# A two-layer cross-attention and feed-forward kernel: written-out step lists for each engine in place of a staged loop

## The chip, the cores and the metric

The kernel runs on all eight cores of one Trainium2 chip. The metric is the device time in microseconds of the slowest core. Each core takes 512 of the 4096 rows of `x`; the context and the weights are the same on the four cores of a batch. Everything is computed in float32: a product of two matrices is made of three TensorE passes over a high and a low part of each operand (`split_matmul`, L91), or of plain float32 matmuls.

## The reference, cut to what matters

```python
x = x + xattn0(layernorm(x), ctx)   # 16 heads of 32: softmax(q k^T / sqrt(32)) v, then Wo
x = x + ffn0(layernorm(x))          # y = relu(x W_fc^T)^2 W_proj^T (2048 wide); five spike steps on y
x = x + xattn1(layernorm(x), ctx)   # one head of 512, biases on q, k, v
x = x + ffn1(layernorm(x))          # x CB^T * (SCB / 127) + bias
```

`x` is (2, 2048, 512), the context (2, 154, 256).

## The kernel before

A core's 512 rows are four row tiles (t = 0 to 3) of 128. Five engines work side by side, each strictly through its own list of steps, and wait for each other on semaphores: TensorE (PE), VectorE (DVE), ScalarE (ACT), GpSimd (POOL) and SyncE (SP), which issues the loads.

**Front.** Each row tile is normalised (`norm_stats`, `norm_moments`, POOL's `inverse_std`, `norm_apply`), turned by PE (`transpose_rows`, L896) and split by ACT (`rows_hi`, L484) and DVE (`rows_lo`, L638). Keys of head group 0, then the queries of group 0 in two halves (`first_product`, L924) follow; `first_queries_hi` (ACT, L491) and `first_queries_lo` (DVE, L646) split them.

**First attention.** Sixteen steps s = 4 g + t, for head group g (four heads) and row tile t. Step s goes through `scores` (PE, six matmuls, L981), `maxima` (DVE, L702), `exponents` (ACT, L527, four heads), `reciprocal` (DVE, L745) and `normalise` (POOL, L417 and L418). Two slots of scores in PSUM alternate, so `scores(s)` waits for the exponents of s - 2. When four tiles of a group are there, PE turns the weights in five blocks (`transpose_probs`, L992), DVE copies each (`probs_copy`, L710) and `values` multiplies them (L1002, L1005). Around this lie the next group's queries (`q_part`, four parts of three matmuls), the values of the context (`values_of_first` L957, `values_of_rests` L963), the keys and values of the second attention (`keys1` L1030, `values1` L1041) and, at the end, `output_product`, sixteen parts of three matmuls.

**Transition.** Behind the last output products come the residual and the second norm per tile, four turns (L896), `folded` (two halves of 16 matmuls, L1054) and the first two blocks of the hidden layer, in halves of the rows. Hidden block 2 is the first that runs over all rows; it waits for the square of block 0.

**Feed-forward and tail.** Sixteen hidden blocks alternate with projections; the second attention and the last product run over row tiles in an order that was already written out by hand (`TAIL_PE` and its three fellows).

**Weights.** 44 tiles of weights go through a ring of seven raw buffers: SP loads tile j when POOL has finished tile j - 7 (`load_weight`, L328); ACT copies the high part (`weight_hi`, L480), POOL subtracts (`weight_lo`, L373). Tiles 0 to 3 are the query weights, 4 to 7 the output weights.

What sets the order before: in the first attention each engine has a loop over s with conditions, whose placement comes from constants:

```python
Q_PARTS = [((), (0,), (1, 2), (3,))] + [((0,), (1, 2), (3,), ())] * (NG - 2)
QUERIES_AT = [3, 3, 3] + [None] * DRAIN
WEIGHTS_AT = {2: 2, 4: 3, 5: 4, 6: 5, 7: 6, 8: 7}
PT_AT = (5, 6, 6, 7, 7)
PV_AT = 8
```

So ACT splits the queries of group g + 1 at step 4 g + 3, directly ahead of that step's exponents, and starts weight tiles 2 to 7 at steps 2 to 8.

Of the kernel before, what the change touches and what calls it, by code (L numbers as in the profile page):

```python
# [51 lines left out]
for _f in range(NF):  # L52
# [15 lines left out]
TAIL_ACT = [("turn_c", 0), ("softmax", 0), ("turn_c", 1), ("turn_p", 0), ("turn_c", 2), ("softmax", 1), ("turn_p", 1),
            ("softmax", 2), ("turn_c", 3), ("turn_p", 2), ("turn_d", 0), ("softmax", 3), ("turn_p", 3), ("turn_d", 1),
            ("turn_d", 2), ("turn_d", 3)]  # L70
TAIL_DVE = [("neurons", 0, 0), ("neurons", 0, 1), ("neurons", 0, 2), ("stats_c", 0), ("neurons", 1, 0), ("apply_c", 0),
            ("neurons", 1, 1), ("neurons", 1, 2), ("turn_c", 0), ("stats_c", 1), ("neurons", 2, 0), ("apply_c", 1),
            ("neurons", 2, 1), ("softmax", 0), ("neurons", 2, 2), ("turn_c", 1), ("stats_c", 2), ("neurons", 3, 0),
            ("apply_c", 2), ("turn_p", 0), ("neurons", 3, 1), ("softmax", 1), ("neurons", 3, 2), ("turn_c", 2),
            ("stats_c", 3), ("middle", 0), ("turn_p", 1), ("apply_c", 3), ("softmax", 2), ("stats_d", 0),
            ("turn_c", 3), ("middle", 1), ("apply_d", 0), ("turn_p", 2), ("softmax", 3), ("stats_d", 1), ("turn_d", 0),
            ("middle", 2), ("apply_d", 1), ("turn_p", 3), ("stats_d", 2), ("apply_d", 2), ("turn_d", 1), ("middle", 3),
            ("stats_d", 3), ("turn_d", 2), ("apply_d", 3), ("finish", 0), ("finish", 1), ("turn_d", 3), ("finish", 2),
            ("finish", 3)]
# [59 lines left out]
def cross_attention_ffn_twice(nc, ctx, dram, out):  # L139
# [81 lines left out]
    tr_filled, tr_hi_done, tr_done = sem("tr_filled"), sem("tr_hi_done"), sem("tr_done")  # L221

# [76 lines left out]
    def blocks_at(s):  # L299

        return [(g, b) for g in range(NG) for b in range(NB) if T * g + PT_AT[b] == s]

    def values_group(s):

        return next((g for g in range(NG) if T * g + PV_AT == s), None)
# [62 lines left out]
    def _(pool):  # L368
# [57 lines left out]
        for s in range(STEPS + 1):  # L426
            if s >= 1:
                normalise(s - 1)
            if s in WEIGHTS_AT:
                weight_lo(WEIGHTS_AT[s])  # L430
        values1_lo(0)
        for j in range(KT + NG, KT + NG + 2):
            weight_lo(j)
        for t in range(T):
            inverse_std("b", t)
        values1_lo(1)
        for j in range(KT + NG + 2, len(WEIGHTS) - KT):
            weight_lo(j)

        def linear_weights(_):  # L440

            pool.wait_ge(rows_loaded["scb"], 16)
            nc.gpsimd.tensor_scalar(scb_rows[:], scb_rows[:], 1.0 / 127.0, None, ALU.mult).then_inc(scb_divided, 1)
            pool.wait_ge(rows_loaded["bias"], 16)
            nc.gpsimd.tensor_scalar(bias_rows[:], bias_rows[:], float(LIF_STEPS), None, ALU.mult).then_inc(bias_scaled, 1)
            pool.wait_ge(scb_divided, 1)
            for j in range(len(WEIGHTS) - KT, len(WEIGHTS)):
                pool.wait_ge(raw_loaded[j % RAW_RING], 16 * (j // RAW_RING + 1))
                nc.gpsimd.tensor_tensor(raw[:, j % RAW_RING], raw[:, j % RAW_RING], scb_rows[:], ALU.mult
                                        ).then_inc(cb_scaled, 1)  # L450
# [10 lines left out]
        parts = {"weights": linear_weights, "rstd_c": lambda t: inverse_std("c", t),  # L461
                 "rstd_d": lambda t: inverse_std("d", t), "bias": add_bias}
        for kind, t in TAIL_POOL:
            parts[kind](t)

    @block.scalar
    def _(act):
# [26 lines left out]
        def keys_hi(part):  # L494

            act.wait_ge(k_filled, part + 1)
            if part == 0:
                act.wait_ge(head_step, GH + 1)
            for two in range(2):
                nc.scalar.activation(keys_of(k_hi, part)[:, :, two], key_bank(part).rearrange("p (g n) -> p g n", n=CTX),  # L500
                                     ACT.Copy, scale=head_scale[:, two:two + 1]).then_inc(k_hi_done, 1)
# [37 lines left out]

        for s in range(STEPS + DRAIN):  # L540
            g, t = divmod(s, T)
            if t == QUERIES_AT[g]:
                product_hi(q_filled, g + 3, q_hi[:, (g + 1) % 2], psum_q[:], q_hi_done)
            if (done := values_group(s - 1)) is not None:
                product_hi(pv_done, done + 1, o_hi[:, done], psum_o[:], o_hi_done)
            if s < STEPS:
                exponents(s)
            if s == 0:
                first_queries_hi(1)
            if s == 1:  # L550
                keys_hi(1)
            if s == 3:
                values_copy()
            if s in WEIGHTS_AT:
                weight_hi(WEIGHTS_AT[s])
            if s == STEPS + 1:
                values1_hi(0)
                weight_hi(KT + NG)
            if s == STEPS + 2:
                weight_hi(KT + NG + 1)  # L560
        product_hi(pv_done, NG, o_hi[:, NG - 1], psum_o[:], o_hi_done)
        folded_hi(0)
        rows_hi(("b", 0), 0)
        rows_hi(("b", 1), 1)
        folded_hi(1)
        rows_hi(("b", 2), 2)
        rows_hi(("b", 3), 3)
        values1_hi(1)
        weight_hi(KT + NG + 2)
        weight_hi(KT + NG + 3)  # L570

        following, end = KT + NG + 4, len(WEIGHTS) - KT
        for f in range(NF):
# [4 lines left out]
            if following < end:  # L578
                weight_hi(following)
# [5 lines left out]
            for j in range(following + 1, min(following + count_here, end)):  # L585
                weight_hi(j)
            following = min(following + count_here, end)
        assert following == end
        for j in range(len(WEIGHTS) - KT, len(WEIGHTS)):
            weight_hi(j)  # L590
# [294 lines left out]
    def _(pe):  # L885
# [172 lines left out]
        for s in range(STEPS + DRAIN):  # L1058
# [6 lines left out]
            if s == 1:  # L1065
                keys(1)
# [171 lines left out]
```

## Time and profile before

| | us |
|---|---|
| median of 3 runs | 219.88 (219.64 to 220.22) |
| the profiled execution, its own time | 219.22 |
| its span on the slowest core (core 1) | 217.7 |
| span of the fastest core (core 2) | 215.5 |
| PE busy on core 1 | 201.0, 92% of the span |
| DVE, ACT, POOL busy | 132.7, 90.1, 111.0 |

The profile is one execution. Its time stands 1.5 above the span of its slowest core, and 0.66 below the median of the runs. The ends of PE's matmuls are modelled and overlap the next one's start, so lengths of PE work are best read from one start to the next.

### The profile page before, as it was taken

The numbers are of one execution on the slowest core, as the hardware profiler recorded it, in microseconds if no ns is written. First come the engines' busy times: TensorE is split into PE (matmuls) and PEld (weight loads), VectorE is DVE, ScalarE is ACT, GpSimd is POOL, SyncE is SP. The second block draws the span as 40 slices with busy tenths as digits, with TensorE's granted clock in tenths as the row PEclk, the third lists the DMA queues.
The fourth block names the chain that finished last, engine by engine and source line by source line (L and its number), as shares of the span: only waits on it lengthen the run. The fifth ranks groups of instructions, "written<-read, shape, count | busy, mean of one in ns | idle before, by whom it ended". The sixth has DMA issues, their size and how long they took to land.

```text
span 217.7 us, 3864 instructions; the slowest of 8 cores (215.5 to 217.7 us)
## 1 busy us (share of the span) xinstructions
PE 201.0 (92%) x1084; PEld 156.4 (72%) x1084; DVE 132.7 (61%) x252; ACT 90.1 (41%) x252; POOL 111.0 (51%) x133
## 2 busy tenths in 40 slices
PE   7579996997999997999999999999999999999785
PEld 7467564373838756888888888887788888887564
DVE  3693567367874249827754553337657787978752
ACT  2346788667543011655754544454460012222210
POOL 2543559945456003489876774449956111114450
PEclk9999999699999999999999999999999999999999
DMA  6997013308501100036575655530000000000022
GB/s 132 263 317 190 2 48 98 99 0 217 218 3 40 58 0 3 0 88 155 178 160 148 148 145 125 164 98 2 3 0 0 0 3 0 2 2 3 0 96 96
DMA packets 11172, 17.97 MB, mean 83 GB/s; under 512 B 1296, under 2 KB 4240, under 8 KB 11024
## 3 DMA queue, kind: packets, MB, share of 16 engines
q1 hardware_dynamic: 11152, 17.73, 30.0%
q8 instruction: 9, 0.15, 0.3%
q14 instruction: 11, 0.09, 0.1%
HBM read 16.68 MB, written 1.05 MB: 81 GB/s over the span
## 4 chain that ended last, share of the span: by engine, by line
PE 75%; DVE 9%; issue 6%; ACT 3%; POOL 3%; DMA 3%; SPq 0%; DVEq 0%; POOLq 0%; ACTq 0%
PE psum_rows L93 10%; PE psum_rows L94 10%; PE psum_rows L95 10%; PE psum_q L93 6%; PE psum_q L95 5%; PE psum_q L94 5%; PE psum_o L93 4%; PE psum_o L95 3%; PE psum_o L94 3%; PE psum_rows L981 3%; DMA x_rows<-x 3%; ACT exps L527 2%; PE psum_tr L992 2%; PE psum_o L1002 2%; DVE stats L620 2%
## 5 line engine op out<-in xcount | busy, mean ns | idle before, releaser
L379 POOL TENSOR_SCALAR var_eps<-mean_var 128x1 f32<-128x1 f32 x16 | 3.9, 246 | 49.6 <-DVE mean_var L625 49.6
L527 ACT ACTIVATE exps<-psum_rows,minus_max 128x154 f32<-128x154 f32 x64 | 24.1, 393 | 12.1 <-DVE minus_max L702 11.2
L373 POOL TENSOR_TENSOR fc_lo<-raw,fc_hi 128x512 fp32r<-128x512 f32 x16 | 21.8, 1372 | 10.2 <-ACT fc_hi L480 10.1
L417 POOL TENSOR_TENSOR probs<-exps,inv_sum 128x512 f32<-128x512 f32 x16 | 16.6, 1040 | 17.9 <-DVE inv_sum L745 17.9
L93 PE MATMUL psum_rows<-pr_hi,h_hi 128*128 128x512 f32 x64 | 25.2, 394 | 0.0
L94 PE MATMUL psum_rows<-pr_lo,h_hi 128*128 128x512 f32 x64 | 25.0, 391 | 0.0
L95 PE MATMUL psum_rows<-pr_hi,h_lo 128*128 128x512 f32 x64 | 24.9, 390 | 0.0
L373 POOL TENSOR_TENSOR pr_lo<-raw,pr_hi 128x512 fp32r<-128x512 f32 x16 | 21.5, 1348 | 6.5 <-ACT pr_hi L480 6.5
L646 DVE TENSOR_TENSOR h_lo<-hidden_rows,h_hi 128x512 fp32r<-128x512 f32 x16 | 15.0, 936 | 14.1 <-ACT h_hi L583 14.1
L702 DVE TENSOR_REDUCE minus_max<-psum_rows 128x4 f32<-128x616 f32 x16 | 12.7, 797 | 10.1 <-PE psum_rows L981 9.7
L710 DVE COPY pt<-psum_tr 128x512 f32<-128x512 f32 (+1 forms) x20 | 13.0, 683 | 6.9 <-PE psum_tr L992 6.9
L832 DVE SCALAR_TENSOR_TENSOR x_rows<-psum_rows,x_rows 128x256 f32<-128x256 f32 x40 | 14.1, 417 | 3.5 <-PE psum_rows L95 3.3
L594 ACT CAST xt_hi<-psum_tr 128x512 fp32r<-128x512 f32 x8 | 4.7, 586 | 26.3 <-PE psum_tr L1150 26.3
L583 ACT CAST h_hi<-hidden_rows 128x512 fp32r<-128x512 f32 x16 | 9.9, 621 | 12.1 <-DVE hidden_rows L814 12.1
L95 PEld LDWEIGHTS psum_rows<-pr_hi,h_lo 128*128 128x128 f32 x64 | 12.0, 188 | 2.6
L93 PEld LDWEIGHTS psum_rows<-pr_hi,h_hi 128*128 128x128 f32 x64 | 12.0, 188 | 2.6
L93 PE MATMUL psum_o<-xt_hi,fc_hi 128*128 128x512 f32 (+1 forms) x36 | 13.5, 375 | 0.4 <-DVE hidden_rows L814 0.4
L94 PEld LDWEIGHTS psum_rows<-pr_lo,h_hi 128*128 128x128 f32 x64 | 12.0, 188 | 2.5
L93 PE MATMUL psum_q<-xt_hi,fc_hi 128*128 128x512 f32 (+1 forms) x36 | 13.4, 372 | 0.2 <-DVE hidden_rows L814 0.2
L814 DVE SCALAR_TENSOR_TENSOR hidden_rows<-psum_o,hidden_rows 128x512 f32<-128x512 f32 x8 | 5.5, 688 | 12.9 <-ACT hidden_rows L577 12.9
L94 PE MATMUL psum_q<-xt_lo,fc_hi 128*128 128x512 f32 (+1 forms) x36 | 13.3, 370 | 0.0
L95 PE MATMUL psum_o<-xt_hi,fc_lo 128*128 128x512 f32 (+1 forms) x36 | 13.3, 370 | 0.0
(184 smaller groups left out, 525.0 us busy)
## 6 DMA issues: line engine op xcount, KB each, us to landing
raw<-weights SPq DMA_DIRECT2D x44, 256.0 KB, 2.9
x_rows<-x SPq DMA_DIRECT2D x4, 256.0 KB, 4.2
wv_sb<-wv SPq DMA_DIRECT2D x2, 512.0 KB, 8.0
wq_sb<-wq SPq DMA_DIRECT2D x1, 1024.0 KB, 9.5
out<-x_rows SPq DMA_DIRECT2D x3, 256.0 KB, 2.1
wk_sb<-wk SPq DMA_DIRECT2D x1, 512.0 KB, 5.4
wk_sb<-wk SPq DMA_DIRECT2D x1, 384.0 KB, 7.8
bv_rows<-bv SPq DMA_DIRECT2D x1, 256.0 KB, 6.6
```

The lines of the kernel that those rows point to most:

```text
L93: nc.tensor.matmul(out, stat[0], mov[0], start=start, stop=False)
L94: nc.tensor.matmul(out, stat[0], mov[1], start=False, stop=False)
L95: return nc.tensor.matmul(out, stat[1], mov[0], start=False, stop=stop)
L373: nc.gpsimd.tensor_tensor(lo, raw[:, j % RAW_RING], hi.bitcast(F32), ALU.subtract).then_inc(w_lo_done, 1)
L417: nc.gpsimd.tensor_tensor(first, tile[:, :, 0:P], scale.to_broadcast([P, GH, P]), ALU.mult)
L527: ins = nc.scalar.activation(exps[:, s % 2, h * CTX:(h + 1) * CTX], score_slot(s)[:, h // 2, (h % 2) * CTX:(h % 2 + 1) * CTX], ACT.Exp, bi ...
L583: nc.scalar.copy(h_hi[:, f % HELD], hidden_rows[:, f % 3]).then_inc(h_hi_done, 1)
L646: nc.vector.tensor_tensor(to, source, hi.bitcast(F32), ALU.subtract).then_inc(done, 1)
L702: nc.vector.tensor_reduce(minus_max[:, s], score_slot(s).rearrange("p a (h c) -> p a h c", h=2), AX_X, ALU.max, negate=True).then_inc(max_ ...
L710: nc.vector.tensor_copy(pt[0:SIZE[b], (NB * g + b) % PT_RING], bank(turn)[0:SIZE[b]]).then_inc(tr_done, 1)
L832: nc.vector.scalar_tensor_tensor(out=x_rows[:, t, cols], in0=psum_rows[:, t, cols], scalar=thresholds[n], in1=x_rows[:, t, cols], op0=ALU. ...
L981: mm = nc.tensor.matmul(score_slot(s)[:, two], q[half, g % 2, rows], k[half, g].rearrange("p a n -> p (a n)"), start=(step == 0), stop=(st ...
```

## The change

The loops and the four tail lists are replaced by one list for each of PE, ACT, DVE and POOL, which names every step from the first to the last. SP's program is not touched. Some steps are cut finer (`keys_hi`, `keys_lo`, `neurons`, `keys1` on DVE, `output_product`, `hidden`, `linear`), and waits that the old order implied are written out. Behind the first column tiles of the second layer of the feed-forward (the first projections) the order is the old one.

```diff
+ORDER_PE = [("warm", 12), ("turn", "a", 0), ("warm", 2), ("turn", "a", 1), ("warm", 2), ("keys", 0), ("turn", "a", 2),
+    ("first", 0, (0, 1)), ("first", 0, (2,)), ("turn", "a", 3), ("keys", 1, 1), ("keys", 1, 0), ("scores", 0),
+    ("keys", 1, 2), ("scores", 1), ("first", 1, (0, 1, 2)), ("q", 1, 0), ("q", 1, 1), ("scores", 2), ("q", 1, 2),
+    ("q", 1, 3), ("scores", 3), ("values_rests",), ("scores", 4), ("q", 2, 0), ("q", 2, 1), ("scores", 5), ("q", 2, 2),
+    ("q", 2, 3), ("scores", 6), ("turn_probs", 0, 0), ("values_first",), ("turn_probs", 0, 1), ("scores", 7),
+    ("turn_probs", 0, 2), ("q", 3, 0), ("q", 3, 1), ("scores", 8), ("turn_probs", 0, 3), ("q", 3, 2), ("scores", 9),
+    ("q", 3, 3), ("turn_probs", 0, 4), ("scores", 10), ("turn_probs", 1, 0), ("turn_probs", 1, 1), ("values_of", 0),
...
+    ("out", 3, 2), ("out", 2, 2), ("out", 2, 3), ("out", 3, 3), ("turn", "b", 0), ("folded", 0), ("turn", "b", 1),
+    ("folded", 1), ("turn", "b", 2), ("hidden", 1, 0, 0), ("turn", "b", 3), ("hidden", 1, 1, 0), ("hidden", 0, 0, 0),
+    ("hidden", 0, 1, 0), ("hidden", 0, 2, 0), ("hidden", 0, 3, 0), ("hidden", 1, 2, 0), ("hidden", 0, 0, 1),
+    ("hidden", 0, 1, 1), ("hidden", 0, 2, 1), ("hidden", 0, 3, 1), ("hidden", 1, 3, 0), ("hidden", 1, 0, 1),
+    ("hidden", 1, 1, 1), ("hidden", 1, 2, 1), ("hidden", 1, 3, 1), ("hidden", 2, 0), ("hidden", 2, 1), ("hidden", 2, 2),
...
+ORDER_ACT = [("table",), ("rows_hi", "a", 0), ("rows_hi", "a", 1), ("w_hi", 0), ("keys_hi", 0, 0), ("w_hi", 1),
+    ("keys_hi", 0, 1), ("rows_hi", "a", 2), ("w_hi", 2), ("first_q_hi", 0), ("rows_hi", "a", 3), ("w_hi", 3),
+    ("w_hi", 4), ("w_hi", 5), ("exp", 0), ("first_q_hi", 1), ("keys_hi", 1, 0), ("keys_hi", 1, 1), ("exp", 1),
+    ("q_hi", 1), ("exp", 2), ("exp", 3), ("exp", 4), ("exp", 5), ("q_hi", 2), ("w_hi", 6), ("exp", 6), ("exp", 7),
+    ("v_copy",), ("exp", 8), ("q_hi", 3), ("exp", 9), ("exp", 10), ("o_hi", 0), ("exp", 11), ("exp", 12), ("w_hi", 7),
...
+ORDER_DVE = [("stats", "a", 0), ("moments", "a", 0), ("stats", "a", 1), ("moments", "a", 1), ("stats", "a", 2),
+    ("stats", "a", 3), ("apply", "a", 0), ("moments", "a", 2), ("apply", "a", 1), ("moments", "a", 3),
+    ("rows_lo", "a", 0), ("apply", "a", 2), ("rows_lo", "a", 1), ("apply", "a", 3), ("rows_lo", "a", 2),
+    ("keys_lo", 0, 0), ("keys_lo", 0, 1), ("first_q_lo", 0), ("rows_lo", "a", 3), ("max", 0), ("max", 1), ("inv", 0),
+    ("first_q_lo", 1), ("max", 2), ("keys_lo", 1, 0), ("keys_lo", 1, 1), ("inv", 1), ("q_lo", 1), ("max", 3), ("inv", 2),
+    ("rests",), ("max", 4), ("inv", 3), ("max", 5), ("inv", 4), ("max", 6), ("inv", 5), ("pt", 0, 0), ("q_lo", 2),
...
+    ("pt", 3, 4), ("o_lo", 3), ("residual1", 0), ("stats", "b", 0), ("moments", "b", 0), ("residual1", 1),
+    ("stats", "b", 1), ("apply", "b", 0), ("residual1", 2), ("moments", "b", 1), ("stats", "b", 2), ("residual1", 3),
...
+ORDER_POOL = [("rstd", "a", 0), ("rstd", "a", 1), ("rstd", "a", 2), ("rstd", "a", 3), ("w_lo", 0), ("w_lo", 1),
+    ("w_lo", 2), ("w_lo", 3), ("w_lo", 4), ("w_lo", 5), ("copy_rests",), ("norm", 0), ("norm", 1), ("norm", 2),
+    ("norm", 3), ("norm", 4), ("norm", 5), ("w_lo", 6), ("norm", 6), ("norm", 7), ("norm", 8), ("norm", 9), ("norm", 10),
+    ("norm", 11), ("norm", 12), ("norm", 13), ("norm", 14), ("norm", 15), ("w_lo", 7), ("v1_lo", 0), ("w_lo", 8),
```

The waits that change with it are few: `claim` on PE waits for the copy of the turn two places back; the parts of `q_part`, `scores(1)` and the later keys wait for the splits of the rows; `output_product` waits for its own group's weight instead of the last one.

## Rows read from the trace of the kernel before

**Rows 1.** Spans of two cores, with the mean granted TensorE clock.

```profile
core 0: 216.2 us, clock 1.000
core 1: 217.7 us, clock 0.992
```

**Rows 2.** Core 1 by stretch: busy time of each engine, clock, DMA.

```profile
14.90:59.98 45.08, 41.38 (x253) 26.96 (x253) 27.78 (x55) 30.98 (x135) 27.48 (x35) 0.96 0.41 116
59.98:82.20 22.22, 21.97 (x107) 13.95 (x106) 10.74 (x20) 4.79 (x17) 6.87 (x9) 1.00 0.08 25
82.20:96.78 14.58, 12.57 (x98) 11.61 (x96) 9.89 (x21) 6.04 (x12) 7.82 (x12) 1.00 0.09 20
```

**Rows 3.** Timeline, PE, 35 to 44 us: start, duration, what [idle before, releaser].

```profile
35.16 1.18 PE L992 MATMUL psum_tr<-ident,probs 128*128 128x128 f32 x8
38.31 0.41 PE L981 MATMUL psum_rows<-k_hi,q_hi 64*128 64x308 f32 x2 [1.97 <-DVE q_lo L646]
...
38.94 0.79 PE L93 MATMUL psum_q<-xt_hi,wq_hi 128*128 128x512 f32 x1
...
43.41 0.41 PE L981 MATMUL psum_rows<-k_hi,q_hi 64*128 64x308 f32 x2
```

**Rows 4.** The same steps on core 0.

```profile
38.41 0.41 PE L981 MATMUL psum_rows<-k_hi,q_hi 64*128 64x308 f32 x2 [1.96 <-DVE q_lo L646]
...
41.97 0.41 PE L981 MATMUL psum_rows<-k_hi,q_hi 64*128 64x308 f32 x2
```

**Rows 5.** Timeline, DVE, ahead of that wait.

```profile
37.37 0.69 DVE L646 TENSOR_TENSOR q_lo<-psum_q,q_hi 128x512 fp32r<-128x512 f32 x1 [0.82 <-ACT q_hi L491]
```

**Rows 6.** Timeline, PE, 49 to 61 us.

```profile
49.09 1.17 PE L992 MATMUL psum_tr<-ident,probs 128*128 128x128 f32 x8
51.11 0.42 PE L981 MATMUL psum_rows<-k_hi,q_hi 64*128 64x308 f32 x2 [0.85 <-DVE q_lo L646]
...
52.20 0.64 PE L1002 MATMUL psum_o<-pt,v_sb 128*32 128x512 f32 x4 [0.39 <-DVE pt L710]
...
59.97 1.09 PE L992 MATMUL psum_tr<-ident,probs 128*128 128x128 f32 x8
60.90 1.88 PE L1041 MATMUL psum_q<-wv_sb,ctx_sb 128*77 128x512 f32 x4
```

**Rows 7.** Timeline, PE, first scores.

```profile
14.90 0.41 PE L981 MATMUL psum_rows<-k_hi,q_hi 64*128 64x308 f32 x2 [0.81 <-DVE q_lo L646]
...
15.95 0.36 PE L924 MATMUL psum_o<-xt_hi,wq_hi 128*128 128x256 f32 x1 [0.36 <-DVE xt_lo L638]
```

**Rows 8.** Timeline, PE, the transition.

```profile
82.20 2.26 PE L1054 MATMUL psum_q<-k_t,wq_sb 128*128 128x154 f32 x16
85.19 0.63 PE L896 MATMUL psum_tr<-ident,xn 128*128 128x128 f32 x4 [0.74 <-DVE xn L633]
...
86.89 2.27 PE L1054 MATMUL psum_o<-k_t,wq_sb 128*128 128x154 f32 x16
88.99 0.60 PE L896 MATMUL psum_tr<-ident,xn 128*128 128x128 f32 x4
...
96.78 0.48 PE L93 MATMUL psum_o<-xt_hi,fc_hi 128*128 128x512 f32 x1 [0.36 <-DVE hidden_rows L814]
```

**Rows 9.** Timeline, DVE, the front.

```profile
6.06 0.55 DVE L633 TENSOR_SCALAR xn<-x_rows,mean_var,rstd 128x512 f32<-128x512 f32 x1 [0.32 <-POOL rstd L382]
7.59 0.69 DVE L620 BATCH_NORM_STATS2 stats<-x_rows 128x6 f32<-128x512 f32 x1 [0.98 <-DMA x_rows<-x]
```

**Rows 10.** Timeline, ACT, the front.

```profile
13.75 0.37 ACT L491 CAST q_hi<-psum_q 128x256 fp32r<-128x256 f32 x1 [0.55 <-PE psum_q L924]
...
16.59 0.39 ACT L527 ACTIVATE exps<-psum_rows,minus_max 128x154 f32<-128x154 f32 x1 [1.30 <-DVE minus_max L702]
```

**Rows 11.** Loads of weight tiles 2 to 5 (L328): issue duration in ns, starts, landing.

```profile
L328 SPq DMA_DIRECT2D raw<-weights x4: 786/1129/1724, 7.1 to 10.9; - x4
...
DMA to landing us min/median/max: 8.0/8.4/8.8
```

More of the change, by code:

```diff
@@ L68 @@
[L68 to L79, printed above, removed]
@@ L297, in score_slot, with evicted, copied @@
         return psum_rows[:, 2 * (s % 2):2 * (s % 2) + 2, 0:2 * CTX]
[L299 to L305, printed above, removed]
+    def evicted(turn):
+        if turn in COPIED_BY_ACT:
+            return pt_by_act, COPIED_BY_ACT.index(turn) + 1
+        return tr_done, DVE_TURNS.index(turn) + 1
+    def copied(engine, g):
+        for b in range(NB):
+            engine.wait_ge(*evicted(("p", g, b)))
     def tile_of_keys(b):
@@ L459, in add_bias @@
             nc.gpsimd.tensor_tensor(x_rows[:, t], x_rows[:, t], bias_rows[:], ALU.add).then_inc(biased, 1)
[L461 to L464, printed above, removed]
+        parts = {"rstd": inverse_std, "w_lo": weight_lo, "copy_rests": copy_rests, "norm": normalise, "v1_lo": values1_lo,
+                 "divide_scb": divide_scb, "bias_x5": bias_times_steps, "scale_cb": scale_cb, "bias": add_bias}
+        for kind, *which in ORDER_POOL:
+            parts[kind](*which)
     @block.scalar
@@ L491, in product_hi, with keys_hi @@
             nc.scalar.copy(to, source).then_inc(done, 1)
-        def keys_hi(part):
+        def keys_hi(part, two):
             act.wait_ge(k_filled, part + 1)
@@ L538, in folded_hi, with relu @@
                        folded_bank(r)[:, 0:2 * CTX].rearrange("p (a n) -> p a n", a=2), m_hi_done)
[L540 to L573, printed above, removed]
+        def relu(f):
             act.wait_ge(fc_filled, f + 1)
@@ L583, in _ @@
             nc.scalar.copy(h_hi[:, f % HELD], hidden_rows[:, f % 3]).then_inc(h_hi_done, 1)
-            count_here = 3 if 1 < f < NF - HELD - 1 else 2
[L585 to L590, printed above, removed]
         def turn_hi(n, t, to, view):
@@ L810, in residual_times_steps, with square @@
             nc.vector.tensor_scalar(x_rows[:, t], x_rows[:, t], float(LIF_STEPS), None, ALU.mult).then_inc(x1_scaled, 1)
-        for f in range(NF):
+        def square(f):
             dve.wait_ge(relu_done, f + 1)
@@ new lines, in _ @@
+        parts = {"stats": statistics, "moments": norm_moments,
+                 "apply": lambda n, t: norm_apply(n, t, xd if n == "d" else xn), "rows_lo": lambda n, t: rows_lo((n, t), t),
+                 "keys_lo": keys_lo, "first_q_lo": first_queries_lo, "q_lo": queries_lo, "max": maxima, "inv": reciprocal,
+                 "pt": probs_copy, "rests": values_of_rests, "o_lo": outputs_lo, "keys1": keys1, "bv_x5": bv_times_steps,
+                 "values1": values1, "residual1": residual1, "m_lo": folded_lo, "square": square, "h_lo": hidden_lo,
+                 "query_bias": query_bias_step, "x1_x5": residual_times_steps, "neurons": neurons,
+                 "turn_c": lambda t: turn_rows("c", t), "softmax": softmax, "turn_p": turn_p, "inv1": reciprocal1,
+                 "middle": middle, "turn_d": lambda t: turn_rows("d", t), "finish": finish}
@@ L884, in _ @@
+        for kind, *which in ORDER_DVE:
+            parts[kind](*which)
     @block.tensor
@@ L1113, in hidden @@
                 mm.then_inc(fc_filled, 1)
         def project(f, t):
-            rows, slot = slice(t * P, (t + 1) * P), f % HELD
-            return split_matmul(nc, psum_rows[:, t], (h_hi[:, slot, rows], h_lo[:, slot, rows]),
-                                (pr_hi[:, slot], pr_lo[:, slot]), f == 0, f == NF - 1)
-        for half in range(2):
-            pe.wait_ge(tr_done, TURNS.index(("b", 2 * half + 1)) + 1)
-            for f in range(2):
-                hidden(f, slice(half * ROWS // 2, (half + 1) * ROWS // 2))
@@ L1201, in keep_busy @@
                 nc.tensor.matmul(psum_turn["d"][:, 0:P], ones[:], ones[:], start=True, stop=True)
-        parts = {"keep_busy": keep_busy, "project": project_held, "turn_c": lambda t: turn_rows("c", t, xn), "scores": scores1, "turn_p": turn_p,
-                 "values": values_out, "turn_d": lambda t: turn_rows("d", t, xd), "linear": linear}
-        for kind, t, *pieces in TAIL_PE:
-            parts[kind](t, *pieces)
+        parts = {"warm": warm, "turn": transpose_rows, "keys": keys, "first": first_product, "q": q_part,
+                 "values_first": values_of_first, "values_rests": values_of_rests, "scores": scores, "turn_probs": transpose_probs,
+                 "values_of": values, "out": output_product, "keys1": keys1, "values1": values1, "folded": folded,
+                 "hidden": hidden, "keep_busy": keep_busy, "project": project, "turn_c": lambda t: turn_rows("c", t, xn),
+                 "scores1": scores1, "turn_p": turn_p, "values": values_out, "turn_d": lambda t: turn_rows("d", t, xd),
+                 "linear": linear}
+        for kind, *which in ORDER_PE:
+            parts[kind](*which)
 def kernel(**inputs):
```

505 lines of the change are left out of this document (222 added, 283 removed), and 5 rows, old and new, of the table ORDER_DVE.

## The prediction

> **What bounds the kernel now.** I read the stretches first [rows 2]: they show which engine leaves no room. In the first attention (14.90 to 59.98, from the first scores to the end of the last) PE is busy 41.4 of 45.1 us, while DVE, ACT and POOL have 27.8, 31.0 and 27.5. From there to 82.20 PE is busy 21.97 of 22.22. In the transition it is busy 12.6 of 14.6. So PE's work, in its order, sets the pace, and what can be won is the time in which it stands or runs slowly. Next I went through PE's timeline for gaps and asked who ended each; the reader is to see five places.
>
> First scores: after the six matmuls at 14.90 PE goes on at 15.95, waiting for a split of rows [rows 7]. Scores 8: it waits 1.97 us by the profile for a split of the queries, `q_lo` [rows 3], which itself waited for ACT's `q_hi` [rows 5]. Right behind that wait the clock falls: from scores 8 to scores 9 core 1 takes 43.41 - 38.31 = 5.10 us, core 0, with the same steps and its clock whole, 41.97 - 38.41 = 3.56 [rows 3, 4]. Scores 12: another wait for `q_lo`, and one for a copy behind it [rows 6]. Transition: turns wait for `xn`, hidden block 2 waits for a square [rows 8]. The cores without the fall of the clock are 1.5 us shorter (216.2 against 217.7) [rows 1]; the metric sees the slower ones.
>
> **The change, part by part.** I measure PE's work from start to start, since ends overlap. Lengths that I need: six score matmuls 38.94 - 38.31 = 0.63 [rows 3]; eight turns 60.90 - 59.97 = 0.93 [rows 6]; sixteen of 128 x 154, 88.99 - 86.89 = 2.10 [rows 8].
>
> *Front: a loss.* DVE now takes the statistics of tiles 2 and 3 ahead of the first `apply`. It started `xn` of tile 0 at 6.06, but tile 2 of `x` landed only for 7.59 [rows 9]; with two statistics behind it (0.69 each, partly overlapped: about 1.2) `xn` starts at 8.8, 2.7 later. That alone would cost PE less, as it waited for later tiles too. What decides is ACT. Its list now has weight tile 2 ahead of `first_q_hi 0`, and tiles 3, 4, 5 ahead of exponents 0. Tiles 2 to 5 are issued at 7.1 to 10.9 and land 8.0 to 8.8 later [rows 11]: tile 2 up to 15.9, tile 5 at 18.9 or after. SP's program is the same, and none of these loads waits for a ring slot, so they land no earlier. With a copy of about 0.5, `first_q_hi 0` starts at 16.5 instead of 13.75 [rows 10]. From there to the first scores it was 14.90 - 13.75 = 1.15 [rows 7, 10], so scores 0 start at 17.65: **+2.7**. Exponents 0 would be ready 16.59 - 14.90 = 1.7 later, at 19.35 [rows 7, 10]; tile 5's copy ends at about 19.5 and holds them by little. Queued behind these copies on ACT are also the rows of tile 3 and, through exponents 0, the second half of the queries. POOL does tiles 2 to 5 (about 1.3 each) ahead of `norm 0`; tile 5 ends near 21.9, about when the first reciprocal is there (21.1), so that costs below 1 us in a chain with slack.
>
> The row says that exponents 0 started 0.89 after the start of a maximum of 0.80, with nothing else due. The Trainium skill (TensorE: Matmul & The Clock Gate, architectural detail in Part 1) says that ScalarE and VectorE take their queue strictly in order, PE alone may pull weight loads forward. By that rule the wait for tile 2 is paid in full (+2.7); if ACT could step over it, the front would cost almost nothing. This page speaks against the change, and I follow it.
>
> *First attention: the gain.* PE has room to absorb the late exponents 0: between scores 0 and scores 2 lie the last keys, scores 1, the second half of the first queries and two parts of the next ones, about 4.9 us, so scores 2 come at 22.5, and their queries are split at 22.3. I went through the four lists in this way up to scores 15, each step at the later of its place in the queue and its semaphores, with the delays of the rows. Result: no wait of PE above 0.3. The queries of a group are complete a step or more ahead of the scores that need them (`q_lo 2` ends near 34.5, scores 8 come near 37.5), the copies of a block lie two turns ahead, and the other engines' 28 to 31 us fit into PE's time [rows 2]. What goes away from the old 45.08 us:
> - first scores: 15.95 - 14.90 - 0.63 = 0.4 [rows 7];
> - ahead of scores 8: 38.31 - 35.16 - 0.93 = 2.2 [rows 3];
> - the fallen clock: 5.10 - 3.56 = 1.5 [rows 3, 4];
> - ahead of scores 12: 51.11 - 49.09 - 0.93 = 1.1, and behind them 52.20 - 51.11 - 0.63 = 0.5 [rows 6];
> - two thirds of the keys (8 matmuls of 128 x 154, half of 2.10) now lie ahead of scores 0, in the time in which PE waits for them anyhow: 1.05.
>
> Together **-6.8**: the stretch takes 38.3 us. Moving `values_first` from step 2 to step 6 and `values_of` by three steps costs PE nothing, it is the same work; it is what fills the places where PE stood. The new loads `wk1`, `wv1` are issued when the last queries are filled, six us earlier, and are needed about as much earlier.
>
> *Behind the last scores up to the last output product:* PE was full for 22.2 us [rows 2] and has the same work: **0**. The output weights are split in time: tile 7 waits behind the last `norm` on POOL, near 61, and is needed by the last group only, near 70. Raw tiles behind it are late by that but not needed before the transition.
>
> *Transition: a gain.* `folded` and the turns are interleaved, the output products end tile by tile, and the hidden blocks 0 and 1 are cut so that other work lies behind the end of block 0. Removed: ahead of the first turn 85.19 - 82.20 - 2.10 = 0.9; between the turns 86.89 - 85.19 - 0.93 = 0.8; in the last turns about 0.6; the wait for the square in front of block 2, 0.5 [rows 8]. I leave 0.1 of the last: **-2.7**; the 14.6 us become 11.9.
>
> *Behind it:* same order, same work, PE full, and POOL begins its weight tiles no later relative to PE: 0. SP's queue gets its slots earlier.
>
> Sum: +2.7 - 6.8 + 0 - 2.7 = -6.8. The profiled execution took 219.2, so it becomes 212.4; the median stands 0.7 above the profiled one, so the forecast is **213.1**. A difference of 0.3% (0.66 us) is about what a measurement of this kernel can tell from none.
>
> **The rivals.**
> *The clock falls elsewhere.* PE's warm-up stays at its place while its first turn moves by 2.7 us, and ahead of scores 0 it stands again. Before, a wait of 1.97 us was enough on core 1 and not on core 0 [rows 3, 4]. If the clock falls in the front, first products slow down but wait for ACT anyhow; if it falls behind scores 0, it costs the 1.54 of [rows 3, 4]: 214.6. The same page of the Trainium skill (Part 1) says the low clock is the default and activity releases it; by that rule a longer hole in the front makes such a fall likely, the trace leaves it open.
> *The stall moves.* With orders this tight, one copy or split ahead of its turn holds PE again for about 2.2 us, and the clock falls behind it as before (1.5): 213.1 + 3.7 = 216.8. For it: ACT and DVE would be at 31 of 38 us. Against: my walk finds a step of slack at each split.
> *The softmax chain keeps its pace.* If not PE but the chain of scores, maximum, exponents and norm set the 45 us, only the moved keys (1.05) and the transition (2.7) are won, the front lost: 2.7 - 1.05 - 2.7 = -1.05, so 218.8. Against it: PE busy 41.4 of 45.1 [rows 2].
> *Slower: the weights land late.* ACT stands for tiles 2 to 5 with every exponent behind it. Each us by which tile 5 lands later is a us on everything. Landing took 8.0 to 8.8 [rows 11]; twice 8.0 would put tile 5 at 26.9 and exponents 0 at 27.5, +8.0: 221.1. It is slower from 7.5 us of delay on. Against: the loads and their order are the same.
>
> **How the numbers follow.** Forecast 0.55, clock 0.14, moved stall 0.14, chain 0.10 (half of it within 0.3%), late weights 0.07 (0.01 of it within). So faster 0.88, same 0.06, slower 0.06. The range: low end, a front that costs about 1 instead of 2.7 where the waits overlap with what PE does, 211.4; high end takes in clock and moved stall, 216.9. That leaves out the chain, the weights and a little below.
>
> **What would show it.** Right: no wait above 0.5 of PE between scores 0 (at 17.65) and the last output product; scores 15 end at 56; hidden block 2 starts at 90.0 instead of 96.78; clock 1.00 behind 18 us; from there on the same distances as before. `first_q_hi` waits for a DMA, tile 2. Wrong: scores s waiting for exponents s - 2 at each step (the chain), a fall of the clock behind 18 us, turns waiting for copies, or hidden block 2 later than 92.

## The result and the profile after

The changed kernel takes 212.68 us, the median of 4 runs (212.54 to 213.34), against 220.05 of the kernel before beside it (219.64 to 220.44). The ratio is 0.967, interval [0.964, 0.970], so 7.4 us are gone; the forecast was 213.1, 6.8 less than 219.88. The profiled execution took 212.72, with a span of 211.2 against 217.7.

The page's head, its line of the granted clock and its chain of waits (PE is on it with 85%, so the sum of PE's work still decides):

```profile
span 211.2 us, 3996 instructions; the slowest of 8 cores (210.2 to 211.2 us)
PE 199.8 (95%) x1084; PEld 158.3 (75%) x1084; DVE 130.4 (62%) x252; ACT 89.9 (43%) x252; POOL 110.0 (52%) x133
PEclk9769999999999999999999999999999999999999
PE 85%; DMA 4%; SPq 4%; DVE 2%; issue 2%; ACT 1%; POOL 0%; DVEq 0%; POOLq 0%; ACTq 0%
```

The stretches on core 0, cut at the same events as [rows 2] (first scores, end of the last scores, first step of the transition, hidden block 2), with busy times of PE, weight loads, DVE, ACT, POOL, clock, DMA:

```profile
17.89:56.78 38.89, 38.36 (x245) 25.30 (x245) 26.85 (x55) 30.18 (x134) 24.33 (x33) 1.00 0.39 108
56.78:78.48 21.70, 21.70 (x106) 14.04 (x105) 12.99 (x25) 5.35 (x16) 9.75 (x11) 1.00 0.12 37
78.48:90.48 12.00, 11.92 (x98) 11.71 (x97) 7.92 (x17) 5.83 (x12) 7.68 (x10) 1.00 0.22 45
90.48:211.20 120.72, 115.09 (x568) 94.88 (x568) 72.91 (x133) 42.20 (x81) 59.92 (x56) 1.00 0.26 68
```

Against [rows 2]: the attention from 45.08 to 38.89, with PE busy for 38.36 of it; the drain from 22.22 to 21.70; the transition from 14.58 to 12.00; the rest took 217.7 - 96.78 = 120.9 and takes 120.7. Ahead of all this scores 0 slipped from 14.90 [rows 7] to 17.89. The sum is +3.0 - 6.2 - 0.5 - 2.6 - 0.2 = -6.5 us of span.

All of PE's waits (releaser: sum, count, mean):

```profile
PE psum_tr L877 <- DVE xn L671: 3.6, 1, 3.6
PE psum_tr L1072 <- DVE xt_lo L820: 1.5, 1, 1.5
PE psum_o L884 <- POOL ones L468: 1.4, 1, 1.4
PE psum_tr L1072 <- DVE xd L671: 1.1, 1, 1.1
PE psum_rows L959 <- DVE q_lo L684: 0.5, 1, 0.5
PE psum_q L171 <- DVE hidden_rows L788: 0.3, 1, 0.3
```

Two are in the front (3.6 and 1.4), two at the second layer's end (L1072, as before), and the one of 0.3 lies behind hidden block 2. Between scores 0 and hidden block 2 only the 0.5 is left; the waits of 1.97, 0.85 and 0.39 of [rows 3, 6] are gone.

PE's timeline: first product, scores 0, 2 and 15, then the transition as in [rows 8].

```profile
14.63 0.41 PE L909 MATMUL psum_q<-xt_hi,wq_hi 128*128 128x256 f32 x1
...
17.89 0.41 PE L959 MATMUL psum_rows<-k_hi,q_hi 64*128 64x308 f32 x2
...
23.43 0.41 PE L959 MATMUL psum_rows<-k_hi,q_hi 64*128 64x308 f32 x2 [0.48 <-DVE q_lo L684]
...
56.17 0.41 PE L959 MATMUL psum_rows<-k_hi,q_hi 64*128 64x308 f32 x2
...
78.48 0.63 PE L877 MATMUL psum_tr<-ident,xn 128*128 128x128 f32 x4
78.95 2.27 PE L1032 MATMUL psum_q<-k_t,wq_sb 128*128 128x154 f32 x16
81.49 2.27 PE L1032 MATMUL psum_o<-k_t,wq_sb 128*128 128x154 f32 x16
...
90.48 0.47 PE L171 MATMUL psum_o<-xt_hi,fc_hi 128*128 128x512 f32 x1
```

DVE's and ACT's timelines of the front on core 0; the second row of DVE is the maximum that exponents 0 need. `xn` starts at 8.78 instead of 6.06 [rows 9]; `first_q_hi 0` at 16.44 instead of 13.75 [rows 10], directly behind the copy of weight tile 2; exponents 0 stand behind the copies of tiles 3, 4 and 5.

```profile
8.78 0.53 DVE L671 TENSOR_SCALAR xn<-x_rows,mean_var,rstd 128x512 f32<-128x512 f32 x1
...
18.69 0.80 DVE L728 TENSOR_REDUCE minus_max<-psum_rows 128x4 f32<-128x616 f32 x1 [0.44 <-PE psum_rows L959]
```

```profile
15.83 0.64 ACT L547 CAST wq_hi<-raw 128x512 fp32r<-128x512 f32 x1
16.44 0.37 ACT L558 CAST q_hi<-psum_q 128x256 fp32r<-128x256 f32 x1
18.71 0.62 ACT L547 CAST wq_hi<-raw 128x512 fp32r<-128x512 f32 x1 [1.25 <-DMA raw<-weights]
19.65 1.25 ACT L547 CAST wo_hi<-raw 128x512 fp32r<-128x512 f32 x2 [0.32 <-DMA raw<-weights]
20.81 0.38 ACT L602 ACTIVATE exps<-psum_rows,minus_max 128x154 f32<-128x154 f32 x1
```

The maximum was ready at 19.49, but exponents 0 started at 20.81, when the copies ahead of them in the list were done. The Trainium skill (TensorE: Matmul & The Clock Gate, Part 1) says that ScalarE takes its queue strictly in order, and the trace agrees.

On core 0 the copy of tile 2 waited for no load: it stood behind the copy of row tile 2, which was late because PE was. On the other seven cores it did wait for its load, by 0.46 to 1.08 us. Core 4:

```profile
15.69 0.62 ACT L547 CAST wq_hi<-raw 128x512 fp32r<-128x512 f32 x1 [1.08 <-DMA raw<-weights]
```

The cores differ most in the front. On cores 0, 1, 3, 5 and 6 the clock fell in the front, between 8 and 14.7, for 3.4 us (6.8 on core 0); there the first product came at 13.6 to 14.6, on cores 2, 4 and 7 at 12.6 to 13.0. `first_q_hi 0` started at 16.0 to 16.75 on all, on seven of them behind tile 2, which landed at 15.4 to 16.2. Falls in the front therefore cost nearly nothing. Cores 1 and 5 have a second fall of 3.4 us near 197, at the second layer's end (clock 0.60 on core 1 between 196 and 200), where no core of the kernel before has one; core 0, the slowest, has none there. Spans and mean clocks of three cores:

```profile
core 0: 211.2 us, clock 0.984
core 1: 210.4 us, clock 0.984
core 2: 210.5 us, clock 1.000
```

### The profile page after: what moved, and what is told of

It reads as the page before. It is cut to its first block, busy times and chain, and to the rows that moved or that the text cites. A ratio compares the mean times of both kernels' runs of the same rounds, so it can differ in the third digit from the quotient of the medians.

```text
span 211.2 us, 3996 instructions; the slowest of 8 cores (210.2 to 211.2 us)
## 1 busy us (share of the span) xinstructions
PE 199.8 (95%) x1084; PEld 158.3 (75%) x1084; DVE 130.4 (62%) x252; ACT 89.9 (43%) x252; POOL 110.0 (52%) x133
## 4 chain that ended last, share of the span: by engine, by line
PE 85%; DMA 4%; SPq 4%; DVE 2%; issue 2%; ACT 1%; POOL 0%; DVEq 0%; POOLq 0%; ACTq 0%
PE psum_rows L171 11%; PE psum_rows L172 11%; PE psum_rows L173 11%; PE psum_q L171 6%; PE psum_q L172 6%; PE psum_q L173 6%; PE psum_tr L971 5%; DMA raw<-weights 4%; PE psum_rows L959 4%; PE psum_o L171 4%; PE psum_o L173 4%; PE psum_o L172 4%; PE psum_o L984 2%; SPq L410 2%; PE psum_o L981 2%
## 5 line engine op out<-in xcount | busy, mean ns | idle before, releaser
L455 POOL TENSOR_TENSOR fc_lo<-raw,fc_hi 128x512 fp32r<-128x512 f32 x16 | 22.1, 1388 | 14.3 <-ACT fc_hi L547 14.3
L602 ACT ACTIVATE exps<-psum_rows,minus_max 128x154 f32<-128x154 f32 x64 | 24.1, 394 | 6.8 <-DVE minus_max L728 6.8
L455 POOL TENSOR_TENSOR pr_lo<-raw,pr_hi 128x512 fp32r<-128x512 f32 x16 | 20.9, 1312 | 6.3 <-ACT pr_hi L547 6.3
L684 DVE TENSOR_TENSOR h_lo<-hidden_rows,h_hi 128x512 fp32r<-128x512 f32 x16 | 14.2, 885 | 15.9 <-ACT h_hi L625 15.9
L625 ACT CAST h_hi<-hidden_rows 128x512 fp32r<-128x512 f32 x16 | 9.9, 620 | 11.3 <-DVE hidden_rows L788 11.3
L171 PE MATMUL psum_q<-xt_hi,fc_hi 128*128 128x512 f32 (+1 forms) x36 | 13.6, 377 | 0.3 <-DVE hidden_rows L788 0.3
L171 PE MATMUL psum_o<-xt_hi,fc_hi 128*128 128x512 f32 (+1 forms) x36 | 13.5, 374 | 0.1
L602 ACT ACTIVATION_READ_ACCUMULATOR exps<-psum_rows,minus_max 128x1 f32 x64 | 13.4, 209 | 0.0
L172 PE MATMUL psum_q<-xt_lo,fc_hi 128*128 128x512 f32 (+1 forms) x36 | 13.3, 371 | 0.0
L173 PE MATMUL psum_o<-xt_hi,fc_lo 128*128 128x512 f32 (+1 forms) x36 | 13.3, 370 | 0.0
```

What stands on the lines that cost most here:

```text
L171: nc.tensor.matmul(out, stat[0], mov[0], start=start, stop=False)
L172: nc.tensor.matmul(out, stat[0], mov[1], start=False, stop=False)
L173: return nc.tensor.matmul(out, stat[1], mov[0], start=False, stop=stop)
L455: nc.gpsimd.tensor_tensor(lo, raw[:, j % RAW_RING], hi.bitcast(F32), ALU.subtract).then_inc(w_lo_done, 1)
L602: ins = nc.scalar.activation(exps[:, s % 2, h * CTX:(h + 1) * CTX], score_slot(s)[:, h // 2, (h % 2) * CTX:(h % 2 + 1) * CTX], ACT.Exp, bi ...
L625: nc.scalar.copy(h_hi[:, f % HELD], hidden_rows[:, f % 3]).then_inc(h_hi_done, 1)
```

## The experiments

The changed kernel was not run again beside them. Each has its ratio to the kernel before on the same chip, to be set against 0.967 [0.964, 0.970]; 0.001 is 0.22 us.

### The front: four lists of steps

**Weight copies back behind the exponents (ACT and POOL; tile 1 moves too).**

```
 ACT: ... ("rows_hi","a",2), ("first_q_hi",0), ("rows_hi","a",3), ("w_hi",1), ("exp",0),
      ("first_q_hi",1), ..., ("w_hi",2), ("exp",1), ("q_hi",1), ("w_hi",3), ("exp",2), ...
 POOL: ... ("norm",0), ("w_lo",2), ("norm",1), ("w_lo",3), ...
```

> Edit to the changed kernel: ACT copies weight tiles 2 to 5 behind exponents 0 to 4 instead of ahead of first_q_hi 0 and exponents 0; POOL's low parts move with them. DVE's front stays (statistics of tiles 2 and 3 ahead of the first apply). Theory (ACT waits for the landing of tiles 2 and 5, and that alone sets the front): on cores whose clock holds, first_q_hi 0 starts 1.8 us after the first product (12.6 to 13.0 in the trace of the changed kernel on cores 2, 4 and 7), so near 14.6 instead of 16.3, and scores 0 near 15.8 instead of 17.4; on cores whose clock falls in the front the first product starts at 13.6 to 14.6, so the gain there is 0 to 0.9. The slowest core decides: 0 to 1.0 us faster than the changed kernel (212.7), 211.7 to 212.7. Rival (DVE's late apply sets the front just as well, ACT's wait only covers it): no gain above 0.3 on any core.

Measured: 0.972 [0.969, 0.975], no gain. ACT no longer waits for a weight, but now the first product is what is late: 13.3 to 14.9, with the clock fallen in the front on all eight cores. Scores 0 come at 16.3 to 18.2. Core 6 is the slowest; PE also waits 0.9 us there for a load of `wk_sb` later on. Its ACT timeline, and its stretches 8 to 12 and 12 to 15 us (clock third from the end):

```profile
16.87 0.37 ACT L558 CAST q_hi<-psum_q 128x256 fp32r<-128x256 f32 x1 [0.94 <-PE psum_q L909]
```

```profile
8.00:12.00 4.00, 2.28 (x11) 2.31 (x12) 2.17 (x6) 0.59 (x1) 1.67 (x4) 0.57 1.13 311
12.00:15.00 3.00, 3.00 (x16) 2.98 (x14) 2.44 (x4) 1.56 (x4) 1.15 (x1) 0.50 0.95 293
```

At the lower of the two clock levels (0.50 is 1.2 GHz) PE is busy all of 12 to 15 us, and `q_hi` waits for PE.

**First `apply` and turns early again (DVE and PE).**

```
-("stats","a",2), ("stats","a",3), ("apply","a",0), ("moments","a",2), ("apply","a",1), ...
+("apply","a",0), ("stats","a",2), ("moments","a",2), ("apply","a",1), ("stats","a",3), ...
-PE: ("warm", 2), ("keys", 0), ("turn","a",2),
+PE: ("warm", 2), ("turn","a",2), ("keys", 0),
```

> Edit to the changed kernel: DVE's and PE's front as in the kernel before (apply of tile 0 ahead of the statistics of tiles 2 and 3, turn of tile 2 ahead of keys 0). ACT's list stays. Theory (ACT's wait for weight tile 2 sets the front): xn of tile 0 again near 6.1 us and no fall of the clock in the front, but first_q_hi 0 still at 16.0 to 16.7 and scores 0 still at 17.2 to 17.9; the time is that of the changed kernel, 212.7 within 0.4. Rival (the late apply is the loss): scores 0 near 15.5, 1.5 to 2.5 us faster, 210.2 to 211.2.

Measured: 0.979 [0.976, 0.982], 2.6 us **slower** than the changed kernel. The first product came at 11.4 to 12.0, and `first_q_hi` still at 15.6 to 17.2: ACT's wait for tile 2 is there. PE thus stands 2.0 to 3.2 us right ahead of scores 0. On six cores its clock fell behind that, at 17 to 24 us, in which PE has only useful work. Core 2, where it fell, and core 4, where it didn't:

```profile
17.66 0.63 PE L959 MATMUL psum_rows<-k_hi,q_hi 64*128 64x308 f32 x2 [2.86 <-DVE q_lo L684]
...
25.36 0.41 PE L959 MATMUL psum_rows<-k_hi,q_hi 64*128 64x308 f32 x2
```

```profile
16.75 0.41 PE L959 MATMUL psum_rows<-k_hi,q_hi 64*128 64x308 f32 x2 [1.97 <-DVE q_lo L684]
...
21.73 0.41 PE L959 MATMUL psum_rows<-k_hi,q_hi 64*128 64x308 f32 x2
```

The same matmuls from scores 0 to scores 2 take 7.70 us on one and 4.98 on the other. Cores 3 and 4, the two without that fall, have the shortest spans, 210.1 and 209.6.

**The same, with PE kept busy while it would stand.**

```
-PE: ("keys", 1, 0), ("scores", 0),
+PE: ("keys", 1, 0), ("warm", 9), ("scores", 0),
```

> e2 with nine warm-up steps of PE (about 2.4 us, results unused) ahead of scores 0, in the time in which PE stood for ACT's wait for weight tile 2. e2 was slower than the changed kernel, with the clock fallen between 17 and 24 us on six of eight cores. Theory (only the clock made e2 slower; the early apply gains nothing since ACT waits): no fall of the clock before the tail, scores 0 at 16.7 to 18.3 as in e2, scores 2 five us behind them, time that of the changed kernel within 0.5 us, 1.5 to 2.5 faster than e2. Rival (the early apply disturbs something else, such as the loads): as slow as e2.

Measured: 0.968 [0.965, 0.970], 2.5 us faster than without the filler. No core's clock fell ahead of the second layer's end; scores 0 at 16.4 to 17.9, scores 2 5.0 later. So the loss of the run above was the clock: useless matmuls in the hole win it back.

**More warm-up at the start.**

```
-ORDER_PE = [("warm", 12),
+ORDER_PE = [("warm", 23),
```

> Edit to the changed kernel: 23 warm-up steps instead of 12 at PE's start, so that PE stays busy until the first turn. Theory (the fall of the clock in the front, seen on five of eight cores, is hidden behind ACT's wait for weight tile 2): clock 1.00 behind 5 us on all cores, first product at 12.6 to 13.0 everywhere, but first_q_hi 0 unchanged at 16.0 to 16.7; time within 0.4 us of the changed kernel. Rival (the clock cost its price, 1.5 us, on the slowest core): 211.2 or less.

Measured: 0.974 [0.972, 0.977], some 1.5 us slower where no difference was expected. The front's falls are gone and the first product is at 13.0 to 13.6, with `first_q_hi` unchanged at 15.3 to 16.9. But on cores 0 and 2 the clock now fell behind scores 0, and scores 2 came at 24.5 and 24.1 against 21.4 to 22.8 on the others. Stretches of core 0:

```profile
12.00:19.00 7.00, 5.09 (x39) 4.29 (x38) 4.82 (x9) 4.91 (x12) 4.42 (x4) 1.00 1.02 290
19.20:22.50 3.30, 3.30 (x18) 2.69 (x17) 1.33 (x3) 1.71 (x9) 3.30 (x5) 0.50 0.88 223
```

**Both halves of the front undone.**

> Edits of e1 and e2 together: the whole front as cheap as in the kernel before. Theory: the front term of the prediction (+2.7 us) is given back, scores 0 near 15.0, scores 2 near 20.3; PE's work behind it is the same, so 2.0 to 2.7 us faster than the changed kernel, 210.0 to 210.7. Rival (the front is absorbed, since PE fills up behind it whatever the start, or the softmax chain takes over as the bound): scores 15 end at the same place within 0.5 us and the time stays above 212.0.

Measured: 210.56 us, 0.960 [0.957, 0.964], the fastest version here: 1.5 us under the changed kernel by the ratios, 2.1 by the spans (209.1 against 211.2). Scores 0 come at 14.6 to 15.9, scores 2 5.0 later, scores 15 start 38.1 behind scores 0, and no clock falls before the second layer's end. The two intervals do not touch, if only just (0.9637 against 0.9644). Core 5, PE and ACT:

```profile
15.93 0.41 PE L959 MATMUL psum_rows<-k_hi,q_hi 64*128 64x308 f32 x2 [0.32 <-DVE q_lo L684]
...
20.91 0.41 PE L959 MATMUL psum_rows<-k_hi,q_hi 64*128 64x308 f32 x2
```

```profile
14.21 0.37 ACT L558 CAST q_hi<-psum_q 128x256 fp32r<-128x256 f32 x1 [0.23 <-PE psum_q L909]
...
17.62 0.39 ACT L602 ACTIVATE exps<-psum_rows,minus_max 128x154 f32<-128x154 f32 x1 [1.87 <-DVE minus_max L728]
```

PE's hole ahead of scores 0 is 0.32 instead of 2.86, and the exponents wait for their maximum, not for a copy.

How much of the second bound is the late `apply` and how much the clock behind it is not settled by one run. The first products allow an estimate: 11.3 to 12.4 here, 13.0 to 13.6 with the late `apply` and a whole clock (more warm-up), 13.3 to 14.9 with both (copies back). So the late `apply` makes about 1.5 us and the clock up to 1.3. Weight copies back together with more warm-up was not run.

### The attention

**One split late again, in the new order.** It goes behind exponents 7; in the kernel before it stood directly ahead of them, so this is later than before.

```
-ACT: ("exp",5), ("q_hi",2), ("w_hi",6), ("exp",6), ("exp",7),
+ACT: ("exp",5), ("w_hi",6), ("exp",6), ("exp",7), ("q_hi",2),
-DVE: ("pt",0,0), ("q_lo",2), ("max",7), ("pt",0,1), ("inv",6), ("pt",0,2), ("max",8),
+DVE: ("pt",0,0), ("max",7), ("pt",0,1), ("inv",6), ("pt",0,2), ("q_lo",2), ("max",8),
```

> Edit to the changed kernel: ACT splits the queries of group 2 behind exponents 7 instead of behind exponents 5, and DVE follows behind copy 2 of the first block. Theory (PE's pace hangs on each split of queries coming ahead of its turn): PE stands about 2.3 us ahead of the first part of the queries of group 3 (near 37 us), nothing gives this back, so 2.3 us slower with the clock whole and up to 3.8 where it falls behind the gap: 214.6 to 216.5. Rival (there is slack in the chain of scores and PE catches up by rearranged waits): below 1 us slower.

Measured: 0.994 [0.992, 0.996], about 5.9 us more than the changed kernel, nearly all of its gain, and more than expected. Core 5, PE's timeline and two stretches:

```profile
41.33 0.77 PE L171 MATMUL psum_q<-xt_hi,wq_hi 128*128 128x512 f32 x1 [3.59 <-DVE q_lo L684]
```

```profile
37.70:41.30 3.60, 0.04 (x1) 0.01 (x1) 2.32 (x5) 2.55 (x10) 1.35 (x2) 0.82 0.29 73
41.30:44.10 2.80, 2.77 (x6) 1.81 (x6) 0.00 (x0) 0.00 (x0) 0.00 (x0) 0.50 0.03 6
```

PE stood 3.6 us, and behind it the clock fell on all eight cores, for 3.4 or 6.8 us. Scores 0 to scores 15 take 43.0 where it fell for 3.4, against 37.8 in the changed kernel: 3.6 of wait and 1.6 of clock. In the second stretch the other engines have nothing to do but wait for PE at 0.50.

**One split early, in the old order.** Only the queries' steps of the kernel before are moved:

```
-QUERIES_AT = [3, 3, 3] + [None] * DRAIN
+QUERIES_AT = [3, 2, 2] + [None] * DRAIN
```

> Edit to the kernel before, one number pair: QUERIES_AT is [3, 2, 2] instead of [3, 3, 3], so ACT and DVE split the queries of groups 2 and 3 one step earlier; all else is the kernel before. Theory (ahead of scores 8 2.2 us, fallen clock 1.5, ahead of scores 12 1.1): 3 to 4.8 us faster than the kernel before (219.9), 215.1 to 217. Rival (the softmax chain keeps the pace, other waits take the place): below 1 us faster.

Measured: 0.988 [0.985, 0.991], a gain of 2.6 by the ratio, below the 3 to 4.8 expected. The falls of the clock near 38 us, which five cores of the kernel before have, are gone (one core has one at 49.8). But where the clock was whole anyway, scores 0 to scores 15 went only from 42.9 to 41.9 us. Core 2, PE's waits between 14 and 60 us:

```profile
PE psum_tr L992 <- DVE pt L710: 1.4, 2, 0.7
PE psum_rows L981 <- DVE q_lo L646: 0.8, 1, 0.8
PE psum_o L1002 <- DVE pt L710: 0.7, 1, 0.7
```

Turns and value products now wait for DVE's copies. The new order reaches 37.8 to 38.1, since it also moves these.

**Values behind scores 3 instead of step 6** (`values_first` ahead of `values_rests`).

> Edit to the changed kernel: values_first (four float32 matmuls, 1.9 us of PE) behind scores 3 instead of behind the first turn of step 6. Theory (PE is full from scores 2 on, so only the sum of its work counts and the place of a filler costs nothing): within 0.4 us of the changed kernel, scores 15 at the same distance from scores 0 (38.1 us). Rival (fillers are needed where they stand: without it PE waits at step 6 for exponents 5 or for copies): up to 1.9 us slower, with a wait of PE between scores 6 and 8.

Measured: 0.972 [0.968, 0.975], scores 0 to scores 15 38.1 to 38.2, against 37.8 on the cores of the changed kernel without a wait there. So this place is worth about 0.3 us in the attention. The median lies 1.0 above the changed kernel by the ratios, but the intervals overlap, and the rest stays open.

### The transition

From the start of the very last matmul of the output products (0.2 to 0.3 ahead of the transition's first step, where that doesn't wait) to hidden block 2, on a core without a fall of the clock there, with the two orders that the change has there:

| output products | turns and `folded` | kernel | us | ratio |
|---|---|---|---|---|
| new | new | changed | 12.3 | 0.967 |
| new | old | first below | 13.5 | 0.972 [0.970, 0.974] |
| old | new | second | 14.3 | 0.984 [0.981, 0.988] |
| old | old | third | 14.8 | 0.982 [0.979, 0.985] |

The edits, first the transition, then the output products:

```
-("turn","b",0), ("folded",0), ("turn","b",1), ("folded",1), ("turn","b",2), ("hidden",1,0,0), ...
+("folded",0), ("turn","b",0), ("turn","b",1), ("folded",1), ("turn","b",2), ("turn","b",3), ("hidden",0,0,0), ...
 (ACT's rows_hi and m_hi, DVE's residual1, stats, apply in the old order as well)
...
-("out",0,1), ("out",0,2), ("out",0,3), ("out",1,2), ("out",1,3), ("out",3,2), ("out",2,2), ("out",2,3), ("out",3,3)
+("out",0,1), ("out",0,2), ("out",1,2), ("out",2,2), ("out",3,2), ("out",0,3), ("out",1,3), ("out",2,3), ("out",3,3)
```

> Edit to the changed kernel: the order from the last output product to hidden block 2 as in the kernel before on PE, ACT and DVE; the attention part and the front stay as changed. Theory (the transition's interleaving is worth 2.7 us by itself): 2.3 to 2.9 us slower than the changed kernel, 215.0 to 215.6, with waits for xn ahead of the first two turns and for the square ahead of hidden block 2. Rival (the gain there comes from output products that end tile by tile, which this keeps): below 1 us slower.

> Edit to the changed kernel: the output products behind values_of 3 in the order of the kernel before (group 2 of all row tiles, then group 3 of all), so that the four row tiles end one behind the other at the very end; the order of the transition behind them stays as changed. Theory (of the 2.5 us that the transition gained, e5 gave back only 1.2; the rest comes from output products that end tile by tile, so that residuals and norms of tiles 0 and 1 start earlier): from the last output product to hidden block 2 13.0 to 13.6 us instead of 12.3, 0.7 to 1.3 us slower than the changed kernel. Rival (the new transition covers the late residuals by itself): 12.3 again, within 0.3 us.

> Edits of e5 and e8 together: output products and transition as in the kernel before. Theory: all of the transition's gain is gone, 14.6 to 14.8 us from the last output product to hidden block 2 (12.3 in the changed kernel, 13.5 in e5), 2.3 to 2.6 us slower than the changed kernel. Rival (something outside both lists helped, such as copies of weights that ACT does earlier): 13.5 to 14.0.

PE's largest group of waits there in these three, in this order:

```profile
PE psum_tr L878 <- DVE xn L672: 0.5, 1, 0.5
```

```profile
PE psum_tr L877 <- DVE xn L671: 2.0, 1, 2.0
```

```profile
PE psum_tr L878 <- DVE xn L672: 1.6, 3, 0.7
```

The first came out at less than half of the loss expected, the second at more; the third as expected by this stretch and by the spans, and at 3.2 by the ratio. With both orders old the 14.8 us of before are back, so these two orders are the whole of the transition's gain. But it can't be divided into two fixed parts: the new outputs alone bring 1.3 (14.8 to 13.5), the new transition 1.2 on top of them and 0.5 without them. The new order asks for the first turn at once, and with the old outputs its rows of `xn` are not there: one wait of 2.0 instead of three of together 1.6. In the second kernel the clock also fell on one core, at 80.8, which took 16.0 there; the slowest spans are 212.3, 213.9 and 213.8 against 211.2, so by them the three cost 1.1, 2.7 and 2.6. By the ratios the last two lie 1.0 and 0.6 us above that, which stays open.

## Why the prediction was right

The total was right (213.1 against 212.68), and each term held within 0.6 us; the reasons were not all right. The closeness is partly luck: the gain by the spans was 6.5 for 6.8, with errors of both signs in the terms, and the profiled execution took 212.72 for 212.4. The 0.7 that were added for the median did not come again; the median lies at the profiled execution.

**Front, +2.7 forecast, +3.0 measured.** Scores 0 were put at 17.65 and came at 17.89; `xn` at 8.8 and came at 8.78; `first_q_hi 0` at 16.5 and came at 16.44. But "What decides is ACT", and "That alone would cost PE less", failed. On core 0, from which these times are, tile 2 was no longer waited for: PE's late work had delayed ACT, and PE was itself busy without a wait up to scores 0, whose `q_lo` was ready at 17.64. The sign named for it, `first_q_hi` behind a load, is there on the other seven cores. There were two bounds of nearly the same length: the copy of tile 2, and the late `apply` with the clock that falls behind it. Undoing the first gave nothing (0.972), undoing the second lost 2.6 (0.979), or nothing with the hole filled (0.968), undoing both gave back 1.5 (0.960), of 2.0 to 2.7 expected. The low end of the range rested on the waits overlapping; they did, and made no gain.

**Attention, -6.8 forecast, -6.2 measured.** That PE has room for all its work in 38.3 us held: 38.36 busy of 38.89. Of the 0.6 that are missing, 0.5 are the wait of scores 2 on core 0. The step that failed is "tile 5's copy ends at about 19.5 and holds them by little": the last copies began at 19.65, and exponents 0 started at 20.81 instead of 19.35, and the second half of the queries is behind them. This is the rival of the late weights in a small form, on one core; the other cores have 37.8 from scores 0 to scores 15. What the old stall was worth is shown by the early split in the old order: 2.6 back, but only 1.0 where the clock was whole anyway, so most of it is the clock. The rest of the gain needed the whole interleaving. What such a stall would cost in the new order is shown by the late split, about 5.9. The forecast's price for it, 2.2 + 1.5 = 3.7, was too low by 2.2, since this split is later than the old one, the wait is 3.6 there and the clock falls on all cores.

**Drain, 0 forecast, -0.5 measured.** [Rows 2] has 0.25 in which PE isn't busy; it is gone. The rest was not followed.

**Transition, -2.7 forecast, -2.6 measured.** The sum held, 12.00 for 11.9, and all of it comes from the two orders. The prediction took the gain from single waits and named three causes without dividing it among them; half of it needs only the output products' order (1.3), and the interleaved turns with the cut of blocks 0 and 1 bring 1.2 only on top of it.

**Behind it, 0 forecast, -0.2 measured.** But "clock 1.00 behind 18 us" failed on cores 1 and 5, with their fall near 197. From scores 0 to the end they take 193.2, the other cores 192.8 to 193.3, so it cost 0.4 us at most.

**The rivals.** The clock did fall elsewhere, on five cores in the front, hidden as that rival's first half says; its second half, a fall behind scores 0, didn't happen in the changed kernel but in two variants close to it, and cost them 1.5 and 2.6. The chain of exponents isn't the bound: there is no wait for `exps`. The moved stall isn't there, and its price is known from the late split.

## What to carry to other kernels

Where two waits of like length end at one place, taking away one can show nothing or even a loss; price them together and test them in pairs. Ask of every hole of PE not only how long it is but what lies right behind it: here a fallen clock was free where PE waited anyhow, and cost 2.7 behind a hole of 2.86 and 1.5 behind one of 1.97 where PE's work was full. An order that wins by interleaving wins as a whole; a part of it on its own may be worth much less (the new transition 0.5 instead of 1.2).

## What the runs showed of the chip that I had not expected

Behind holes of 1.4 to 3 us the clock fell on some cores and not on others with the same steps: 1.97 before scores 8 on core 1 [rows 3] and not 1.96 on core 0 [rows 4]; 2.86 ahead of scores 0 on core 2 and not 1.97 on core 4 of the early `apply`; 1.61 ahead of scores 0 on core 0 with more warm-up, and not 1.61 at the same place on core 4 of the changed kernel. Behind 3.6 it fell on all eight in the late split. The Trainium skill (TensorE: Matmul & The Clock Gate, Part 1) has the low clock as the default; here, where a fall ended before the kernel did, it had lasted 3.4 or 6.8 us at 0.50. With twenty-three instead of twelve warm-up steps at the start, the falls in the front, where they were free, went on all cores, but two cores fell behind scores 0 instead, which cost 1.5 us. Nine such steps in the hole itself removed that fall on all eight cores of the early `apply`.
